# Three-part bf16 row maxima in the second attention, context norms computed early, and a reworked final stage

## What was changed

The maxima of a half become three bf16 parts that add up to the float32 value; they go through a bf16 matmul with the identity and through bf16 selectors. The statistics and normalisation of all context rows move to the first expert stage, in place, and the copies of context rows go. VectorE's order in a half of the second attention changes: `second_norm` and `xnS` come ahead of `choose`. In the second experts the index copies per tile go, the scatter lags by five tiles instead of four, and the transposes of the overflow weights are made there, two sequences at a time. In the last loop these transposes and copies are gone, eight buffers take the place of four, and the four rows of a token lie together in memory.

```diff
+        nm16 = nmb[:, 0:HEADS].rearrange("p (g k) -> p g k", g=NG)
+        nm_rest = nmb[:, HEADS:2 * HEADS].rearrange("p (g k) -> p g k", g=NG)
+        nm3 = sb("nm3", [P, P], BF16)
+        nm_part = [nm3[:, :].rearrange("p (g k) -> p g k", g=NG)[:, :, 4 * k:4 * k + 4] for k in range(3)]
...
 # TensorE
-                        last = mm(core[0:T, g, c * P:(c + 1) * P], pick[r, c, 0:T], nmT[r, :],
+                        last = mm(core[0:T, g, c * P:(c + 1) * P], pickb[r, c, 0:T], nm3T[r, :],
                                   start=False, stop=(c == 3), skip_group_check=True)
...
-                        last = tr(m0[0:LAT, P:P + CTX], cS[:, :], ident[0:CTX, 0:CTX])
+                        last = tr(m0[0:LAT, P:P + CTX], ctx_sb[:, h.batch, :], ident[0:CTX, 0:CTX])
...
-                    tr(m0[:, 0:P], nm[:, :], ident).then_inc(s_nmt, 1)
+                    mm(m0[:, 0:P], nm3[:, :], identb[:, :], start=True, stop=True).then_inc(s_nmt, 1)
...
+            def over_t(u, j):
+                pe.wait_ge(s_hT, u.count(1, -1))
+                if positive(j):
+                    pe.wait_ge(s_poT, j)
+                tr(bank[4][:, P:2 * P], pover[:, 2 * j:2 * j + 2, :].rearrange("p b e -> p (b e)"), ident)\
+                    .then_inc(s_pot, 1)
...
 # TensorE, last loop
-                tr(bank[q][0:E1, 0:P], poS[:, k, 0:E1], ident).then_inc(s_pot, 1)
-                pe.wait_ge(s_poT, u.count(1, 1))
...
-                mm(bank[2 + q][:, 0:P], poT[0:E1, k, :], y127[:, :], start=True, stop=True)\
+                mm(bank[2 + q][:, 0:P], pover[rows, b - q:b - q + 2, :].rearrange("p b e -> p (b e)"),
+                   y127[rows, :], start=True, stop=True).then_inc(s_ov, 1)
...
 # ScalarE, last loop: gone
-                af(poS[:, k, 0:E1], pover[:, bass.ds(i * RC + k, 1), :].rearrange("p o e -> p (o e)"),
-                   ACT.Copy).then_inc(s_po, 1)
...
-                af(poT[0:E1, k, :], bank[k % 2][0:E1, 0:P], ACT.Copy).then_inc(s_poT, 1)
...
 # GpSimd
+            def context_roots():
...
+                g_.tensor_scalar(crs[:, :], cstat[:, :, 1], 1.0, EPS, ALU.mult, ALU.add).then_inc(s_cadd, 1)
...
+                g_.tensor_tensor(crs[:, :], crs[:, :], neghalf[0:CTX, :].to_broadcast([CTX, NB]), ALU.pow)\
+                    .then_inc(s_crstd, 1)
...
-            experts(E1, TILES0, 4, xn1_d, c_d, lambda j: ids[:, j % RING:j % RING + 1],
-                    lambda j: idr[:, j % RING:j % RING + 1], indices_there)
+            experts(E1, TILES0, 5, xn1_d, c_d, lambda j: ids1[:, j:j + 1],
+                    lambda j: list1_i[:, j, 0:1], indices_there)
...
 # VectorE, first experts
+            def context_stats(b):
+
+                six = (st_c, st_x) if b % 4 else (st_3, st_h)
+                for k in range(2):
+                    v_.bn_stats(six[k][0:CTX, 0:6], ctx_sb[:, b + k, :])
+                after()
+                for k in range(2):
+                    last = v_.bn_aggr(cstat[:, b + k, :], six[k][0:CTX, 0:6])
...
+            def context_rows(b):
...
+                for k in range(2):
+                    last = v_.tensor_scalar(ctx_sb[:, b + k, :], ctx_sb[:, b + k, :], cstat[:, b + k, 0:1],
+                                            crs[:, b + k:b + k + 1], ALU.subtract, ALU.mult)
...
+                if j < NB // 2:
+                    context_stats(2 * j)
+                elif j >= TILES0 - NB // 2:
+                    context_rows(2 * (j - TILES0 + NB // 2))
...
 # VectorE, second attention
+            def split_maxima():
+
+                after()
+                copy(nm_part[0], nm16)
+                after()
+                v_.tensor_tensor(nm_rest, nm16, nm_part[0], ALU.subtract)
+                after()
+                copy(nm_part[1], nm_rest)
+                after()
+                return v_.tensor_tensor(nm_part[2], nm_rest, nm_part[1], ALU.subtract)
...
-                v_.tensor_reduce(nm[:, :].rearrange("p (g k) -> p g k", g=NG)[:, :, 0:4],
-                                 core[:, :, 0:4 * T].rearrange("p g (c t) -> p g c t", c=4),
-                                 AX.X, ALU.max, negate=True).then_inc(s_nm, 1)
+                v_.tensor_reduce(nm16, core[:, :, 0:4 * T].rearrange("p g (c t) -> p g c t", c=4),
+                                 AX.X, ALU.max, negate=True)
+                split_maxima().then_inc(s_nm, 1)
...
                 if h2:
                     first_norm(h2)
-                    if h2.a:
-                        context_norm(h2, 0)
                 if t6 and t6.a:
                     destinations(t6)
+                if h2:
+                    second_norm(h2)
+                if t3 and t3.a:
+                    dve.wait_ge(s_nrstd, t3.gb(1, 1))
+
+                    dve.wait_ge(s_xnd[t3.bs], t3.pair(16) + 16 * (NB // 2))
+                    normalise(xnS[:, t3.bs, :], xres[:, t3.batch, :], st_n).then_inc(s_xn, 1)
                 if t5 and t5.a:
                     choose(t5)
-                if h2:
-                    second_norm(h2)
-                    if h2.a:
-                        context_norm(h2, 1)
...
-                    normalise(xnS[:, t3.bs, :], xres[:, t3.batch, :], st_n).then_inc(s_xn, 1)
...
 # VectorE, second experts
-                copy(wcol[:, k:k + 1], list1[:, one, 1])
-                v_.tensor_scalar(ids[:, k:k + 1], list1_i[:, one, 0], NTOK - 1, None,
-                                 ALU.bitwise_and).then_inc(s_idx, 1)
+            v_.tensor_scalar(ids1, list1_i[:, :, 0], 2, NTOK - 1, ALU.logical_shift_right,
+                             ALU.bitwise_and).then_inc(s_idx, 1)
...
+            def over_T(j):
+                dve.wait_ge(s_pot, j + 1)
+                copy(pover[:, 2 * j:2 * j + 2, :].rearrange("p b e -> p (b e)"), bank[4][:, P:2 * P])\
+                    .then_inc(s_poT, 1)
...
 # SyncE, last loop
-            c_v4 = c_d.rearrange("(k t) d -> t k d", k=TOPK)
+            c_v4 = c_d.rearrange("(t k) d -> t k d", k=TOPK)
```

More of the change, by code:

```diff
@@ L126, in build_program @@
         rd = sb("rd", [P, HEADS])
-        rdx = sb("rdx", [P, 512])
+        rdx = sb("rdx", [P, 2 * P])
         rS = sb("rS", [P, 512])
@@ L133, in build_program @@
         zT = sb("zT", [P, P])
-        cS = sb("cS", [CTX, LAT])
+        cstat = sb("cstat", [CTX, NB, 2])
+        crs = sb("crs", [CTX, NB])
         yT = sb("yT", [P, P])
@@ L183, in build_program @@
         RING = 8
[L184 to L187, removed]
+        RC = 8
+        ids = denT[:, 0:TILES0].bitcast(I32)
         xg = qT[:, :, :].rearrange("p a (b d) -> p (a b) d", d=P)
@@ L208, in build_program @@
         nmT = rdx[:, P:2 * P]
-        list1 = kbd[:, 0, 0:2 * (E1 + 4)].rearrange("p (e c) -> p e c", c=2)
+        nmb = sb("nmb", [P, 2 * HEADS])
+        nm16 = nmb[:, 0:HEADS].rearrange("p (g k) -> p g k", g=NG)
+        nm_rest = nmb[:, HEADS:2 * HEADS].rearrange("p (g k) -> p g k", g=NG)
+        nm3 = sb("nm3", [P, P], BF16)
+        nm_part = [nm3[:, :].rearrange("p (g k) -> p g k", g=NG)[:, :, 4 * k:4 * k + 4] for k in range(3)]
+        nm3T = sb("nm3T", [P, P], BF16)
+        pickb = sb("pickb", [P, 4, P], BF16)
+        identb = sb("identb", [P, P], BF16)
+        list1 = kbd[:, 0, 0:2 * E1].rearrange("p (e c) -> p e c", c=2)
         list1_i = list1.bitcast(I32)
[L211 to L215, removed]
+        ids1 = kbd[:, 2, 0:E1].bitcast(I32)
+        y127 = kbd[:, 1, 0:P]
+        cb = [big[:, 512 * k:512 * k + 512] for k in range(RC)]
         csum2 = prob
-        acc = pTm[:, 0, :].rearrange("p (b d) -> p b d", d=P)
-        acc2 = pTm[:, 1, :].rearrange("p (b d) -> p b d", d=P)
-        outS = kT[:, :].rearrange("p (b d) -> p b d", d=P)
+        acc, acc2, outS = (big[:, 512 * RC + P * RC * k:512 * RC + P * RC * (k + 1)]
+                           .rearrange("p (b d) -> p b d", d=P) for k in range(3))
         core = ctx.enter_context(nc.psum_tensor("core", [P, 4, 512], F32))
@@ L302, in build_program @@
         s_yld = [sem(f"s_yld{k}") for k in range(RING)]
-        s_cld = [sem(f"s_cld{k}") for k in range(RC)]
-        s_po, s_pot, s_poT = sem("s_po"), sem("s_pot"), sem("s_poT")
+        s_cld, CLD = s_ids, 16 * (TILES0 // RING)
+        s_pot, s_poT = sem("s_pot"), sem("s_poT")
         s_ov, s_acc, s_cs, s_fin = sem("s_ov"), sem("s_acc"), sem("s_cs"), sem("s_fin")
-        s_out = [sem(f"s_out{k}") for k in range(RC)]
+        s_out, OUT = s_yld, 16 * (E1 // RING)
         N_LOADS = 2 * 17
@@ L524, in _ @@
                 sp.wait_ge(s_yld[k], 16 * (E1 // RING))
-            sp.dma_start(y127[:, :], y127_d).then_inc(s_y127d, 16)
+            for q in range(2):
+                sp.dma_start(y127[E1 * q:E1 * q + E1, :], y127_d).then_inc(s_y127d, 16)
             for k in range(RING):
                 sp.wait_ge(s_ysc[k], 16 * ((TILES0 + E1) // RING))
-            c_v4 = c_d.rearrange("(k t) d -> t k d", k=TOPK)
+            c_v4 = c_d.rearrange("(t k) d -> t k d", k=TOPK)
             def load_c(i, k):
@@ L553, in _ @@
```

(109 more changed lines are left out.)

## The program it belongs to

```python
x = x + xattn0(layernorm(x), ctx)           # 16 heads of 8
x = x + ffn0(layernorm(x))                  # 8 experts, one per token
x = x + xattn1(layernorm(x), ctx)           # the second attention, below
x = x + ffn1(layernorm(x))                  # 64 experts, top 4, 128 slots each

# xattn1: self-attention (causal mask after the softmax), then cross-attention with ctx
def _mha(x, y, ...):                        # y is x, then ctx (120 x 64 per sequence)
    xn, yn = _ln(x, lnx_g, lnx_b), _ln(y, lny_g, lny_b)
    q, k, v = xn @ wq, yn @ wk, yn @ wv     # 16 heads of 32
    a = softmax(q @ k.T * 32 ** -0.5)
    x_out = x + (a @ v) @ li1_w + li1_b
    h = gelu(_ln(x_out, ln3_g, ln3_b) @ li2_w + li2_b)
    return x_out + h @ li3_w + li3_b

# ffn1: slots past the 128th of an expert read the row of its slot 127
buf = zeros((E, CAP, h)).at[expert_id, pos].set(perm_x)
y = (silu(...) * ...) @ w2
out = zeros((T, h)).at[token_idx].add(y[expert_id, pos] * perm_probs)
```

## Where the time went without the edit

| | us |
|---|---|
| time, median of 3 (range) | 2899.13 (2895.03 to 2909.22) |
| the profiled execution | 2899.08 |
| its span | 2896.4 |
| busy TensorE / VectorE / ScalarE / GpSimd | 2502.6 / 2031.1 / 1629.3 / 1582.5 |
| same, of 500 us in the second attention (1500 to 2000) | 483.87 / 430.74 / 366.09 / 343.41 |
| same, of 100 us in the second experts (2600 to 2700) | 58.19 / 38.53 / 15.78 / 63.83 |
| same, of the last 97 us (2800 to 2897) | 70.30 / 57.76 / 25.50 / 46.40 |

### Profiler output for the unedited kernel

One profiled execution on the slowest core, in us unless ns is written; L12 is line 12 of the kernel. 1 busy time (PEld: TensorE's weight loads), 2 busy tenths in 40 slices (PEclk: granted clock), 3 DMA queues, 4 the chain that ended last, 5 costly groups with the idle time before them and its releaser, 6 DMA issues. The chain is left out here.

```text
span 2896.4 us, 96105 instructions
## 1 busy us (share of the span) xinstructions
PE 2502.6 (86%) x35080; PEld 1907.9 (66%) x35080; DVE 2031.1 (70%) x6395; ACT 1629.3 (56%) x3538; POOL 1582.5 (55%) x2644
## 2 busy tenths in 40 slices
PE   6999999966774899999999999999999999845567
PEld 4666666646663677777777777777777777633333
DVE  3667777753332588888888888888888888743345
ACT  3445555523332577777777777777777777621112
POOL 1222222235552456676666666666676666646654
PEclk9999999979887999999999999999999999965555
DMA  8111111111112000000000000000000000001137
GB/s 227 53 34 39 39 39 39 39 25 37 38 38 101 5 8 8 8 8 8 6 8 8 8 8 8 8 8 8 6 8 8 8 8 7 5 13 38 41 104 210
DMA packets 152819, 95.55 MB, mean 33 GB/s; under 512 B 42239, under 2 KB 144273, under 8 KB 151842
## 3 DMA queue, kind: packets, MB, share of 16 engines
q1 hardware_dynamic: 133410, 72.50, 8.9%
q0 software_dynamic: 18944, 16.91, 2.3%
HBM read 51.55 MB, written 39.03 MB: 31 GB/s over the span
## 5 line engine op out<-in xcount | busy, mean ns | idle before, releaser
L1133 POOL TENSOR_SCALAR st_h<-st_h 128x1 f32<-128x1 f32 x192 | 36.6, 191 | 559.4 <-DVE st_h L1330 542.0
L1220 POOL DMA_INDIRECT list_d<-pay,dest x256 | 269.9, 1054 | 117.4 <-issue 103.7
L1631 DVE TENSOR_REDUCE rdx<-core 128x16 f32<-128x1920 f32 (+1 forms) x128 | 284.4, 2222 | 69.5 <-PE core L757 69.4
L1060 ACT ACTIVATE kbd<-core 128x1024 f32<-128x1024 f32 (+1 forms) x256 | 247.0, 1016 | 31.2 <-PE core L795 26.7
L790 PE MATMUL core<-qT,pTm 32*128 32x128 f32 (+1 forms) x4096 | 237.3, 288 | 0.4 <-ACT rdx L1046 0.4
L795 PE MATMUL core<-rdx,cst 32*128 32x128 f32 (+1 forms) x4096 | 234.9, 275 | 1.2 <-issue 0.8
L795 PEld LDWEIGHTS core<-rdx,cst 32*128 32x128 f32 (+1 forms) x4096 | 189.4, 186 | 7.3 <-issue 3.4
L757 PEld LDWEIGHTS core<-pTm,qT 32*128 32x128 f32 x4096 | 125.8, 186 | 99.5 <-issue 93.7
L790 PEld LDWEIGHTS core<-qT,pTm 32*128 32x128 f32 (+1 forms) x4096 | 173.2, 185 | 19.2 <-issue 10.7
L1077 ACT ACT_TABLE_LOAD x128 | 164.2, 1283 | 2.4
L1171 POOL DMA_INDIRECT qT<-xn_d,ids x136 | 131.5, 967 | 54.5 <-issue 38.7
(11 more groups left out here) (239 smaller groups left out, 7501.7 us busy)
## 6 DMA issues: line engine op xcount, KB each, us to landing
c_d<-zeros SPq DMA_DIRECT2D x64, 256.0 KB
xn_d<-xnS SPq DMA_DIRECT2D x128, 64.0 KB
vS<-c_d SPq DMA_DIRECT2D x32, 256.0 KB, 3.5
oT<-c_d SPq DMA_DIRECT2D x32, 256.0 KB, 3.6
big<-in_w SPq DMA_DIRECT2D x1, 4096.0 KB, 12.2
yb<-y_d SPq DMA_DIRECT2D x64, 64.0 KB, 1.8
list_d<-pay,dest POOLq DMA_INDIRECT x256
out<-kT SPq DMA_DIRECT2D x64, 64.0 KB, 2.7
```

Source lines behind the costliest of these rows:

```text
L1060: af(pTb[0:u.T, 2 * k:2 * k + 2, :], core[0:u.T, 2 * k:2 * k + 2, :], ACT.Exp, scale=SCALE).then_inc(s_pexp, 1)
L1220: g_.indirect_dma_start(out=list1_d, out_offset=bass.IndirectOffsetOnAxis(ap=dest[:, v.bs, k:k + 1], axis=0), in_=pay[:, v.bs, k, :], in_o ...
L1631: v_.tensor_reduce(nm[:, :].rearrange("p (g k) -> p g k", g=NG)[:, :, 0:4], core[:, :, 0:4 * T].rearrange("p g (c t) -> p g c t", c=4), AX ...
```

## Timing with the edit

The edit cost 3.4% of the run time.

The changed kernel takes 2998.12 us, median of 9 runs (2991.34 to 3009.14), against 2899.66 us, median of 10 runs of the kernel before (2892.38 to 2909.22). The ratio is 1.0342, 95% interval 1.0324 to 1.0359: slower by 3.4%. The profiled execution of the changed kernel has a span of 3005.3 us, 108.9 more than the 2896.4 of before; it is one of the longer runs, so what is read from it adds up to 109 us and not to 98.

A forecast was written before the change was run, and what follows sets the result against it. It took TensorE and VectorE as both nearly full in the second attention. 38 us there plus 5 (first experts) minus 20 (second experts) minus 22 (last loop) gave +1; leaning slightly better, it forecast 2892 us, range 2845 to 2932.

The forecast's parts named there:

- split of the maxima, two halves: Second attention, VectorE: four dependent operations on 16 columns per half, about 0.9 us per half, 1.8 per pair.
- context norm moved out: Second attention, VectorE: moving the context norm out returns about 0.6 us per pair.
- mask cast and `tmp` freed from GpSimd's mask work: Second attention: the reorder cuts these operations from 1.10 and 1.09 us to some 0.2 and 0.35, about 1.6 back.
- `tmp` waits for the reciprocal root: Second attention: `tmp` now waits for the root, whose power alone takes 0.64 us; about 1.1 in all.
- `xnS` meets the mask work instead: Second attention: after the reorder `xnS` will probably meet GpSimd's mask work, costing about 0.7 us.
- The bound: Second attention: TensorE (busy 97%) and VectorE are both nearly full, so a gain must come out of both.
- the idle 0.75: Second attention: VectorE's idle of about 0.75 us per pair ahead of the self half's maxima is returned.
- TensorE's saving: Second attention: with bf16 selector matmuls TensorE takes an estimated 0.5 to 0.6 us less per half.
- way to the slower side: Second attention: short casts also meet GpSimd's work, VectorE loses 1.2 us per pair, about 2930 us; slower had chance 0.29.
- The order of VectorE's work: Second attention: the reorder gives about 1.6 us back, against about 1.1 for `tmp` and about 0.7 for `xnS`.
- The end: Second experts: index-copy waits gone and a longer lag, 20 us less; last loop: step from 1.5 to about 1.15, 22 less.
- The first experts: First expert stage: the context work moved there adds perhaps 5 us.

## Afterwards

### Why the prediction was wrong

The main cause of the loss is the split of the maxima into three bf16 parts, by the room that it takes on VectorE. With float32 maxima in its place and all else of the change kept, the kernel took 2862.1 us, 136 us less than the changed kernel and 1.3% less than the one before; with the four operations of the split put back behind the float32 maxima, where nothing reads them, it took 3025.6 us. With the bf16 work on TensorE kept and the four operations left out (the maxima rounded to one bf16 part) it took 2847.8 us. VectorE works through its queue in the second attention with few gaps (1.7 us of 26.8 per pair spent waiting for other engines in the changed kernel), so what is added to it comes out nearly whole: in the traces of the two kernels with float32 maxima the four operations put VectorE's next one off by 1.31 us in the self half and 1.26 in the cross half, 164 us in 64 pairs, and between the first and last maxima the kernel with them took 154 us more (1745.7 and 1591.8 us).

The prediction added up the terms of VectorE per pair. The durations below are means over some 45 pairs of the traces before and after the change, from the start of an operation to the start of the next on VectorE:

| term, us per pair | predicted | measured |
|---|---|---|
| split of the maxima, two halves | +1.8 | +2.37 |
| context norm moved out | -0.6 | -0.64 |
| mask cast and `tmp` freed from GpSimd's mask work | -1.6 | -1.40 |
| `tmp` waits for the reciprocal root | +1.1 | +1.21 |
| `xnS` meets the mask work instead (and the cast of the indices) | +0.7 | +0.73 |
| idle ahead of the maxima and of `xo` | -0.75 | -0.15 |
| sum, with some small ones (-0.25) | +0.6 | +1.87 |

By the halves the pair grew by 1.84 us (25.0 to 26.8), which is 118 us in 64 pairs, where the prediction had 38. Two terms make nearly all of the difference: the split, 0.57 more than forecast, and the idle, of which 0.60 less came back.

- The bound and most of the prices were right: VectorE's order of work in the second attention, the context norm, the collisions with GpSimd, and the new wait of `tmp` came within 0.2 us each.
- One step that failed is "the idle 0.75" which VectorE was to get back. VectorE waits there for TensorE's scores, and the prediction let the gain of TensorE, 0.5 to 0.6 us per half, shorten that wait. It put at nothing that TensorE in turn has to wait for the parts of the maxima: 35.6 us between 1500 and 2300 us, and 12.4 more for `denT`, VectorE's transposition of the softmax denominators, which stands behind the split; it did neither before. In 15 of 57 cross halves that wait cost TensorE its clock: the granted clock fell to 0.50 for some 3 us, and those halves took 13.3 us for 11.8. The Trainium skill, "TensorE: Matmul & The Clock Gate", Part 1, says that the clock follows how busy the engine has lately been, with two levels; the granted clocks of 1.00 and 0.50 agree (2.4 and 1.2 GHz).
- Where the clock stayed up, the idle did come back: VectorE waited 0.13 us ahead of the self half's maxima (0.70 before the change), but 1.06 after a cross half that had lost it, and 0.5 more ahead of `xo`, the sum at the end of a half. With TensorE's wait filled by four unneeded matmuls the kernel was 16 us faster (2982.2 us), and the idle term came to -0.56 instead of -0.15. So this step failed mostly by the clock.
- TensorE's saving is 0.45 us per half. Measured without the split (with the maxima rounded) it is worth 14 us in all; with the four operations on VectorE in both kernels it is 27 us (3025.6 with float32 selectors, 2998.1 with bf16), after what the wait for the parts and the lost clock take back.
- The other step that failed is the size of the split: 2.37 us per pair, a third more than the 1.8 of the sum. A 16-column operation takes 0.17 us and starts its follower after 0.25, close to what the prediction took from a small cast, and the four together cost 1.02 us in the 10 self halves in which none was held up; but in 78 of 88 halves at least one of the four took 0.27 to 0.48 us, each of them beside an operation of GpSimd with two inputs. In the changed kernel, both engines:

```profile
1904.20 0.45 POOL L1241 TENSOR_TENSOR ss<-zeros,li3b 128x128 f32<-128x128 f32 x1 [0.20 <-POOL zeros L1235]
1904.27 0.42 DVE L1649 TENSOR_TENSOR nmb<-nmb,nm 128x16 f32<-128x16 f32 x1
```

  The subtraction ends with GpSimd's addition, at 1904.65 to 1904.69; where GpSimd does nothing of the kind it takes 0.17. The Trainium skill, "SBUF — State Buffer", section "Who interferes with whom", says that a VectorE instruction with two inputs in SBUF contends with a GpSimd instruction that reads SBUF, and this row agrees. The prediction named this as its way to the slower side, with 1.2 us per pair and 2930 us; the collisions are real, but they are only a part of it: some 0.3 us per pair.
- The order of VectorE's work, which the prediction priced at about zero, is worth nothing with the split (2995.7 us with the old order back, where TensorE lost its clock in 37 of 59 cross halves) and 9 us without it.
- The end: the last loop gained 22.3 us, as forecast, by a step of 1.16 us instead of 1.5. The second experts gained 4 us, not 20: with the wait for the indices gone, GpSimd waited 34.7 us for the scaled rows, and its idle ahead of the scatters fell from 58.9 us to 54.4 only. The first experts took 12.5 us more, not 5; that it is the context work on VectorE there was not tested alone.

### What to carry to other kernels

Where one engine's queue is full, price a change by what it adds to that queue, and count a saving on the engine beside it only as far as the full one waits for that engine: here 2.4 us per pair on VectorE bought 0.9 on TensorE, while VectorE had waited only 0.7 us per pair for TensorE, and the saving by itself was worth 14 us of 2862. Four dependent operations on no more than 16 columns cost 1.0 us, and 1.1 to 1.3 with what GpSimd held up. A wait that is new on TensorE can cost twice, once by itself and once by the clock that it loses, and the granted clock of short stretches shows it.

### What the runs showed of the hardware

- A wait of 1.25 us followed by one of 0.32, in a stretch at clock 1.00, was followed by about 3 us at 0.50, in 15 of 57 cross halves and not in the rest, many of which had waits as long: 1.25 and 0.32 us ahead of 1933.78 went without loss. Which of them are hit was not found out.
- Matmuls that nobody needs, put into such a wait, made the kernel faster (2998.1 to 2982.2 us), and between 1500 and 2300 us the mean granted clock was 1.00 for 0.98.
- The bf16 selectors took 0.34 us per step of scores and selectors, where the float32 ones took 0.45 (from start to start, 1811.56 to 1811.90 us in the changed kernel and 1816.39 to 1816.84 in the one before): a saving of 0.11 us a step, 0.45 per half, not the 0.5 to 0.6 of the estimate.
